# The key column of each edge chunk cast by ScalarE instead of GpSimd

### What is the reference?

```python
xs, xd = x[src], x[dst]
att = sigmoid(xs @ W_att[:d] + xd @ W_att[d:] + b_att)
aggregated = segment_sum((xs @ W_msg + b_msg) * att, dst, 6250)
h = gru(aggregated, x)                       # gates r, z, n
x = layernorm(x + batchnorm(h))
agg_in = segment_sum(edge_attr, dst, 6250)   # sorted: windows
agg_out = segment_sum(edge_attr, src, 6250)  # unsorted: scattered first
x = layernorm(x + x @ W_node.T + agg_in @ W_in.T + agg_out @ W_out.T + glob @ W_glob.T + bias)
```

### What does the change do?

`key(c)`, which waits until the slot's earlier chunk has been scattered and then casts 128x8 values into column 128 of the slot's rows, leaves GpSimd's program and enters ScalarE's. Keys 0 to 8 stand ahead of the unit loop, key c from 9 on behind the sigmoids of unit (353 c - 2600) / 100, and those that fall past the last unit in the GRU's steps. The scatters still wait for `key_made`.

```diff
--- before.py
+++ after.py
@@ -62,6 +62,8 @@
 Y_GROUP = 3
 X_PIECES = 4
 SUMS_BEFORE = 4
+
+KEYS_BEFORE = 9
 GROUPS_FIRST = 2
 
 
@@ -380,6 +382,13 @@
         for g in range(2, NGROUPS):
             groups_at[32 * (g - 2) + 8] = g
         fetch_before = {max(3, round(8.3 * (g - 2.2))): g for g in range(FETCHES, NGROUPS)}
+        keys_at, keys_late = {}, {}
+        for c in range(KEYS_BEFORE, NC):
+            n = (353 * c - 2600) // 100
+            if n < NUNITS:
+                keys_at.setdefault(n, []).append(c)
+            else:
+                keys_late.setdefault(2 * sum(map(len, keys_late.values())) + 1, []).append(c)
         ZERO_PIECES = -(-NB * REST_TILES // ZERO_ROWS)
 
 
@@ -519,20 +528,8 @@
                 pool.indirect_dma_start(fetched_src[:, s], None, column(src), bass.IndirectOffsetOnAxis(ap=rp_idx[:, g:g + 1], axis=0)
                                         ).then_inc(fetched[s], 16)
 
-            def key(c):
-                s = c % EA
-                if c >= EA:
-                    pool.wait_ge(scattered[s], 16 * TPC * (c // EA))
-                nc.gpsimd.tensor_copy(ea[:, s, :, P], low[:, c]).then_inc(key_made, 1)
-
-            pool.wait_ge(low_made, 1)
-            pool.wait_ge(pads_zero, 1)
-            for c in range(EA - 1):
-                key(c)
             for c in range(NC):
                 s = c % EA
-                if c + EA - 2 < NC and c >= 1:
-                    key(c + EA - 2)
                 if c == 1:
                     pool.wait_ge(pointers_made, 1)
                     for g in range(2):
@@ -574,6 +571,13 @@
             act.dma_start(b_msg_sb[:, 0:P], b_msg.rearrange("(o d) -> o d", o=1).to_broadcast([P, P])).then_inc(w_msg_loaded, 16)
             act.dma_start(b_msg_sb[:, P:P + 1], b_att.rearrange("(o d) -> o d", o=1).to_broadcast([P, 1])).then_inc(w_msg_loaded, 16)
 
+
+            def key(c):
+                s = c % EA
+                if c >= EA:
+                    act.wait_ge(scattered[s], 16 * TPC * (c // EA))
+                nc.scalar.activation(ea[:, s, :, P], low[:, c], ACT.Copy).then_inc(key_made, 1)
+
             def sigmoids(u, m):
                 if m == 0:
                     act.wait_ge(b_loaded[u % B_RING], 16 * (u // B_RING + 1))
@@ -622,6 +626,10 @@
                 act.wait_ge(early_kept, k + 1)
                 act.dma_start(early_dram[:, 2 * k * P:2 * (k + 1) * P], early_ring[:]).then_inc(early_stored, 16)
 
+            act.wait_ge(low_made, 1)
+            act.wait_ge(pads_zero, 1)
+            for c in range(EA):
+                key(c)
             act.wait_ge(b_turned, 1)
             nc.scalar.activation(b_rows[0:NB], b_bank, ACT.Copy).then_inc(b_kept, 1)
             act.wait_ge(b_stored, 16)
@@ -629,8 +637,12 @@
                 load_b(first)
             act.wait_ge(y_kept, Y_GROUPS)
             act.wait_ge(y_ps, Y_GROUPS)
+            key(EA)
+            key(EA + 1)
             for m in range(NPARTS):
                 sigmoids(0, m)
+            for c in range(EA + 2, KEYS_BEFORE):
+                key(c)
             act.wait_ge(start_done, 1)
             act.wait_ge(pointers_ps, 1)
             for m in range(NPARTS):
@@ -645,6 +657,8 @@
                 if uu >= 1 and m < NPARTS and uu + 1 < PANELS:
                     act.wait_ge(part_summed, NPARTS * (uu - 1) + m + 1)
                     sigmoids(uu + 1, m)
+                for c in keys_at.get(n, []):
+                    key(c)
                 if uu >= EARLY_PANEL - 1 and m in (4, 5):
                     load_early(2 * (uu + 1 - EARLY_PANEL) + m - 4)
                 if uu >= EARLY_PANEL and m == UNITS - 1:
@@ -689,6 +703,8 @@
                     keep_early(e // 2)
                 if t + 1 < GS:
                     gru_gates(t + 1, first_gru)
+                for c in keys_late.get(t, []):
+                    key(c)
                 if e < 2 * PAIRS and e % 2 == 1:
                     store_early(e // 2)
                 gru_new(t, first_gru)
```

### Where does the old version spend its time?

One profiled execution on the slowest core, in us unless ns is written; L12 is line 12 of the kernel. 1 busy time (PEld: TensorE's weight loads), 2 busy tenths in 40 slices (PEclk: granted clock), 3 DMA queues, 4 the chain that ended last, 5 costly groups with the idle time before them and its releaser, 6 DMA issues.

```text
span 1450.7 us, 28788 instructions
## 1 busy us (share of the span) xinstructions
PE 1299.7 (90%) x10377; PEld 1220.9 (84%) x10377; DVE 1233.3 (85%) x2305; ACT 768.2 (53%) x2442; POOL 963.6 (66%) x964
## 2 busy tenths in 40 slices
PE   2688999999899999989899999899997999689996
PEld 2667888998888989988798999889997999589996
DVE  9669889999999999999899988898881777568886
ACT  0085776777677767767576666666630222201223
POOL 2777877887778887777788887877777777000000
PEclk9958999999999999999999999999999999799998
DMA  6298565556656544333335454554558775576772
GB/s 188 78 229 201 142 146 144 144 138 145 164 143 155 142 107 128 111 101 102 97 99 159 129 166 134 153 157 132 173 158 300 216 212 154 201 242 217 235 241 76
DMA packets 259078, 230.61 MB, mean 159 GB/s; under 512 B 21597, under 2 KB 227043, under 8 KB 258291
## 3 DMA queue, kind: packets, MB, share of 16 engines
q1 hardware_dynamic: 188356, 125.50, 31.0%
q0 software_dynamic: 27264, 57.60, 12.9%
q10 hardware_dynamic: 43310, 45.61, 11.6%
HBM read 136.32 MB, written 92.30 MB: 158 GB/s over the span
## 4 chain that ended last, share of the span: by engine, by line
POOL 37%; PE 37%; issue 12%; DVE 7%; DMA 3%; ACT 2%; SPq 2%; DVEq 0%; POOLq 0%; ACTq 0%
POOL by_src L550 35%; PE ps L1427 9%; PE ps L1515 7%; PE ps L1404 6%; PE ps L1323 4%; PE ps L1416 2%; DMA ea_all<-by_src 2%; POOL ea_all L526 2%; PE ps L1461 2%; PE ps L1462 1%; ACT panels L581 1%; SPq L447 1%; PE ps L1366 1%; DMA ea_all<-in_edge_attr 1%; PE ps L1537 1%
## 5 line engine op out<-in xcount | busy, mean ns | idle before, releaser
L550 POOL DMA_INDIRECT by_src<-ea_all,scatter_all x832 | 899.0, 1080 | 259.1 <-issue 239.0
L581 ACT ACTIVATE panels<-b_ring,table_all 128x140 f32<-128x140 f32 x2205 | 682.0, 397 | 300.6 <-PE ps L1427 300.5
L1427 PE MATMUL ps<-panels,table_all 128*128 128x140 f32 x4410 | 587.9, 288 | 14.2 <-ACT agg_ring L591 14.2
L1427 PEld LDWEIGHTS ps<-panels,table_all 128*128 128x128 f32 x4410 | 554.9, 194 | 21.9 <-issue 19.8
L1022 DVE TENSOR_TENSOR panels<-panels,ps 128x980 f32<-128x980 f32 x315 | 365.5, 1169 | 57.9 <-PE ps L1416 29.1
L1009 DVE TENSOR_TENSOR hots_all<-tab_all 128x984 bf16<-128x984 bf16 (+1 forms) x632 | 303.1, 541 | 0.0
L1416 PE MATMUL ps<-hots_all 128*128 128x245 bf16 x1260 | 189.5, 275 | 37.5 <-DVE panels L1022 36.9
L1323 PE MATMUL ps<-hot_all,ea_all 128*128 128x72 f32 x1664 | 211.7, 283 | 10.5 <-DVE acc_in L1045 9.0
L1323 PEld LDWEIGHTS ps<-hot_all,ea_all 128*128 128x128 f32 x1664 | 205.1, 201 | 18.5 <-issue 15.7
L1416 PEld LDWEIGHTS ps<-hots_all 128*128 128x128 bf16 x1260 | 121.4, 100 | 60.5 <-issue 46.9
L1404 PE MATMUL ps<-hot_all,ea_all 128*128 128x128 f32 x768 | 94.6, 276 | 0.0
(11 more groups left out here) (210 smaller groups left out, 1031.0 us busy)
## 6 DMA issues: line engine op xcount, KB each, us to landing
ea_all<-in_edge_attr SPq DMA_DIRECT2D x104, 512.0 KB, 4.7
ea_all<-by_src ACTq DMA_DIRECT2D x48, 528.0 KB
ea_all<-by_src SPq DMA_DIRECT2D x24, 1056.0 KB, 5.1
by_src<-zero SPq DMA_DIRECT2D x42, 528.0 KB
by_src<-ea_all,scatter_all POOLq DMA_INDIRECT x832
ea_all<-by_src SPq DMA_DIRECT2D x12, 792.0 KB, 4.8
messages<-table_all SPq DMA_DIRECT2D x1, 3168.0 KB
b_ring<-b_dram ACTq DMA_DIRECT2D x45, 70.0 KB
```

The lines of the kernel that those rows point to most:

```text
L550: pool.indirect_dma_start(by_src if c >= LATE_CHUNK else by_src[0:BASE + REST], bass.IndirectOffsetOnAxis(ap=scatter_all[:, c, j:j + 1], a ...
L581: last = nc.scalar.activation(panel[u % 2][:, h], b_ring[:, u % B_RING], ACT.Sigmoid, bias=table[:, h, P:P + 1])
L1427: last = mm(agg_bank, table[:, h, 0:P], panel[uu % 2][:, h], start=(h == 0 and uu + 1 < EARLY_PANEL), stop=(h == NB - 1))
```

### How long did it take before?

| | |
|---|---|
| Time, median of 3 | 1456.44 us (1453.41 to 1467.4) |
| The profiled execution's own time, and its span | 1452.5 us, 1450.7 us |
| TensorE matmul busy | 1299.7 us (90%) |
| VectorE busy | 1233.3 us (85%) |
| ScalarE busy | 768.2 us (53%) |
| GpSimd busy | 963.6 us (66%) |
| Chain that ended last | GpSimd 37%, TensorE 37%, issue 12%, VectorE 7%, DMA 3%, ScalarE 2% |

### What was predicted before the run?

It took ScalarE's new in-order wait for GpSimd's scatters as the limit: 57 us missing, less 22 saved and some 3 of slack, about 32 us late; 1456 + 32 = 1488 us, range 1460 to 1508 us.

### Faster or slower?

Change in run time: +2.2%.

The changed kernel takes 1492.81 us (median of 4 runs, 1484.56 to 1495.93) against 1458.8 us for the kernel before, measured beside it (1453.41 to 1467.4). The ratio is 1.0219, with a 95% interval of [1.0152, 1.0286]: slower, by about 2%. The profiled execution took 1495.93 us, of which 1494.1 us are its span.

A forecast was written before the change was run, and what follows sets the result against it.

The forecast's parts named there:

- The work is nearly free: On ScalarE, about 0.2 to 0.4 us of added work twice a panel, which its idle time takes in.
- GpSimd saves 0.33 us a chunk: On GpSimd, 0.47 us of cast and 0.16 us of issue go, a 0.30 us gap returns: about 11.6 us a chunk.
- a gap of 0.30 us: On GpSimd, an issue gap the change gives back per chunk, set against the cast and issue removed.
- The lag: At key 72, due at unit 228, ScalarE's wait for scatters leaves the panels about 32 us late.
- The 57 us: At 790 us, 38 of the 544 scatters key 72 needs are missing, at 1.49 us each.
- the 22 us: GpSimd's saving over 68 chunks, taken off the lag at key 72.
- the slack of 3 us: ScalarE can lag some 3 us before VectorE stands; taken off the panels' lag.
- After 790 us neither grown nor made up: After 790 us units take longer, so the lag stays and the stages behind the panels start later by as much.
- The sum: Whole kernel: 1456 us plus the 32 us lag gives 1488 us.
- The other side: GpSimd's scatters lose long outliers, 10.1 us a chunk; keys never waited for, about 1450 us; no separate chance given.

### Why was the prediction right, and where its terms were off?

**The main cause.** The change puts a wait for GpSimd's scatters between ScalarE's sigmoids, and everything behind that wait in ScalarE's program stands too. The key of chunk c may be cast only when chunk c-5 has been scattered, and the schedule asks for a key every 3.53 units of the attention loop. At the loop's own pace of 3.02 us a unit that is one per 10.7 us, while GpSimd needed 11.95 us a chunk before and 11.60 us after. ScalarE therefore stood 45.0 us for scatters, 42.0 us of it between 300 and 830 us; TensorE and VectorE stood behind it, and a unit took 3.33 us. With only the wait put on ScalarE, and the casts left on GpSimd, the kernel took 1497.44 us, against 1492.81 us for the whole change and 1460.08 us for the kernel before. With the casts on ScalarE and no wait it took 1462.33 us. With the change as it is, but the keys placed by GpSimd's pace, it took 1454.48 us.

**The work is nearly free: right.** The prediction said that ScalarE's idle time takes in the casts. A cast took 201 ns in the middle, 104 of them about 21 us, and the kernel that had them beside GpSimd's casts was no slower (1.0011 [0.9978, 1.0044]).

**GpSimd saves 0.33 us a chunk: near in size, made up otherwise.** The prediction took 0.47 us of cast and 0.16 us of issue off a chunk and added a gap of 0.30 us, all read from one place of the timeline. With the keys well placed, GpSimd issued 339 scatters between 300 and 790 us, 11.56 us a chunk; with GpSimd casting and ScalarE casting idly it was 328, 11.95 us a chunk: 0.39 us saved. In the second of these a cast on GpSimd took 0.37 us in the mean; in the first that is gone, but GpSimd's idle time between scatters is 0.13 us a chunk longer, which leaves 0.24 us. The rest came from the scatters, 1.099 us each against 1.120 us, about 0.16 us a chunk, and for that the prediction had no term.

In the kernel before, a cast on GpSimd took 215 ns in the middle, 360 ns in the mean and up to 1837 ns; on ScalarE it never took more than 219 ns. The timeline of the kernel before shows a long cast, and the one of 0.47 us, beside VectorE's work:

```profile
541.44 1.90 DVE L1009 TENSOR_TENSOR hots_all<-tab_all 128x984 bf16<-128x984 bf16 x4
...
541.97 1.43 POOL L526 CAST ea_all<-low 128x8 f32<-128x8 bf16 x1
...
552.31 1.92 DVE L1009 TENSOR_TENSOR hots_all<-tab_all 128x984 bf16<-128x984 bf16 x4
...
553.81 0.47 POOL L526 CAST ea_all<-low 128x8 f32<-128x8 bf16 x1
```

VectorE's four comparisons, which read two tensors, end at 543.34 us, and the cast that began among them ends at 543.40 us; four more end at 554.23 us, and the cast that began among them at 554.28 us. The Trainium skill, "GPSIMD Engine Reference", section 1 (Specifications), says that GpSimd's SBUF interfaces are shared with VectorE, with contention when a VectorE instruction reads two SBUF inputs or runs in a two-port mode. By that rule the long casts fall where such work runs, and this trace agrees in this place, 1.43 us against a median of 0.215 us; no run here varied VectorE's work to test it.

**The lag: right mechanism, 13 us too small.** The prediction put the panels 32 us late: 57 us for the 38 scatters that key 72, due at unit 228, still lacks at 790 us, less 22 us that GpSimd saves, less 3 us that ScalarE can lag before VectorE stands. The trace shows unit 228 at 785 us before and at 830 us after, 45 us late. Three terms make up the difference. The 57 us were counted from 790 us, though the unit is passed at 785 us, which is 5 us. The 544th scatter, put at 847 us by the old pace, came at 830 us, so the saving counted that way was 17 and not 22 us; in the kernel before it came at 844 us, so that 3 of the 17 us are an error in the pace. And the slack of 3 us, for which the prediction read no row, does not show. 57 + 5 - 17 = 45.

The saving is not the casts' alone either, and here the step was wrong in its reason. The prediction gave all of the 22 us to the work taken off GpSimd. With the wait alone, and GpSimd still casting, 541 scatters had been issued by 830 us, against 544 with the change and 532 in the kernel before, and the last panel's sum began at 1135.16 us, against 1134.11 us with the change. So most of what GpSimd gained shows with the casts left where they were. The runs leave open where it came from: without casts on it, GpSimd had 544 scatters out at 830 us when the other engines were held up and 545 when, with the keys paced, they were not.

**After 790 us neither grown nor made up: right.** The lag was 45 us at unit 228 and 42.9 us at the last panel's sum. Between 790 and 1092 us a unit of the kernel before took 3.55 us, more than GpSimd's pace asks, so the lock lets go, and ScalarE waited for scatters only 1.8 us after 790 us and before 900 us. There was little room to catch up: TensorE was busy for 286 of these 302 us in both kernels.

**The sum: 1488 us against 1492.81 us, in part by luck.** Two things offset each other. The lag in the profiled pair is 43 us, but the medians lie only 34 us apart; the profiled execution of before was among its fastest (1452.5 us against a median of 1458.8 us) and that of after at the top of its range. So the forecast met the medians' 34 us with a lag of 32 us that the traces show to be too small.

**The other side: wrong as a size.** The prediction's rival had scatters without long outliers, 10.1 us a chunk, so that no key is waited for, and 1450 us. Scatters did shorten, from 1.116 us to 1.104 us between 300 and 790 us, which is far from 0.96 us. What it said of a kernel in which no key is waited for was nearly met when the keys were placed later: 1454.48 us.

**The clock follows the waits.** TensorE's granted clock was 0.92 between 300 and 550 us, against 1.00 before. It was 0.91 with the wait alone, 0.99 with the keys five units later, and 1.00 with the keys paced. Behind one stop of the changed kernel, at 523 us, TensorE had stood 4.33 us, and the 15 matmuls recorded after it took 3.84 us, 0.256 us each, with a granted clock of 0.50; 18 of the same line took 2.31 us at 542 us in the kernel before, 0.128 us each, with a granted clock of 1.00. Those are its two levels, 1.2 and 2.4 GHz. The Trainium skill, "TensorE: Matmul & The Clock Gate", section "HAM oscillation — how this bites in real kernels", describes a kernel in which TensorE waits for data tile after tile and starts each tile at the slow clock; this trace shows that pattern behind the stop at 523 us. As the loop's pace in the locked stretch is GpSimd's (3.48 units a chunk), the slow matmuls mostly fall into time that was lost already; how much they add was not measured by itself.

### What carries over to other kernels?

Moving a small operation to an idle engine moves its wait too, and on an engine that executes in order the wait is what costs: price the operation by when its input is ready against when its place in the program comes, not by its duration. Where places are set by a rate (one key per 3.53 units), compare that rate with the producer's measured pace in the trace; a deficit of 0.9 us a chunk becomes some 40 us over 45 chunks. And put the wait as near as possible before its consumer: a key placed at unit 3.53 c - 26 was asked for before it could be made, and that was at least four chunks before it was needed. Placed five units later it still cost 21 us; placed by GpSimd's own pace it cost nothing.

### What did the runs show that was not expected?

The chain of waits of the kernel before runs through GpSimd for most of the time between 300 and 780 us, yet it was no measure of what a faster GpSimd is worth. The chain's head in that stretch, by line, in the kernel before:

```profile
by line: POOL by_src L550 73.2%; issue 21.6%; POOL ea_all L526 3.1%; POOL fetched_dst L517 1.0%; POOL fetched_src L519 1.0%; POOLq L548 0.1%; POOLq L547 0.0%
```

The same for the kernel with the keys paced, where GpSimd needs 0.39 us less for a chunk (the line goes on with smaller shares):

```profile
by line: PE ps L1443 24.3%; DVE panels L1038 13.0%; DVE hots_all L1025 12.9%; ACT panels L585 9.0%; issue 8.3%; PE ps L1339 7.2%; PE ps L1432 5.4%; DVE place L902 3.9%; DVE hot_all L1044 3.2%; DVE ranks_all L892 2.3%; DVEq L1055 1.1%; DVE o
```

GpSimd has left the chain, which over the whole span is now TensorE 57%, VectorE 27% and ScalarE 6%, and the time fell by only 0.48% [0.25%, 0.7%], about 7 us. TensorE's sums had waited for a loaded chunk only 1.1 us, in two waits, between 150 and 840 us in the kernel before. The chain passes through a load that began at 789 us, and goes back from it through all of GpSimd's earlier scatters. A chain says which work ended last, and not by how much the next one was behind. Where the 7 us come from, when those waits were 1.1 us, stays open.
